# Keeping h in PSUM in the FFN part of a cross-attention + FP4 FFN kernel: three up banks, all roundings of h on VectorE

## The chip, the cores and the metric

One Trainium2 chip, 8 cores, each with its own 16 of the 128 sequences (1024 tokens, 8 tiles of 128 tokens); no core talks to another. The metric is the device time in microseconds of the slowest core. Engines below: TensorE (PE), VectorE (DVE), ScalarE (ACT), GpSimd (POOL), SyncE (SP, stores).

## The reference

x is (128, 64, 128), the context has the same shape. An attention block (mLSTM with gates, 8 heads of 16) is added to x, then an FFN with blockwise FP4 rounding. Only the FFN is touched:

```
def fp4_quant_dequant(x):              # blocks of 16 along the last dim
    xb = x.reshape(shape[:-1] + (shape[-1] // 16, 16))
    scale = max(max(abs(xb)) / 6.0, 1e-12)
    xn = xb / scale
    q = GRID[searchsorted(MID, abs(xn))] * sign(xn) * scale
def fp4_linear(x, w):  return quant(x) @ quant(w).T
gate = fp4_linear(x, w_gate)           # 128 -> 352
y = fp4_linear(x, w_up)                # 128 -> 352
h = silu(gate) * y
return fp4_linear(h, w_down)           # 352 -> 128
x = x + ffn(layernorm(x))
```

## The kernel before, in words

All engines run programs of their own, written out by hand as tables of (step, index), and wait for each other through semaphores. An engine works its table strictly in order. The tables are at L425 (GpSimd), L605 (ScalarE), L897 (VectorE) and L1113 (TensorE). x, weights and constants are loaded at the start; the attention part fills the first 50 us.

The FFN goes over 8 tiles t of 128 tokens; the last tile is cut in two parts (128 and 224 columns), so the parts are i = 0..8 (PARTS, L59). SBUF buffers of a tile come from rings of four (RING). The steps of a part are:

- gate_up (TensorE, L1057, L1060): gate into the bank GG, up into the bank GU. Both have two banks each, even and odd tiles. It waits until h of tile t-2 is made.
- silu_gate (ScalarE, L558): silu of the gate, PSUM to SBUF.
- h_product (VectorE, L836): h = silu x up, into SBUF. h_max (L842): largest of each block of 16, 22 values a row. h_wide (L848): scale from it. h_inverse (L854). h_scale (L863): hy = h x inverse.
- square_h (ScalarE, L567) and magic_h (L574): hsq and hw, from which the rounding step of each value comes.
- h_round (VectorE, L870): hs = hsq + hy + constant. For parts 0 and 1 GpSimd does it instead (h_round_early, L392: hs = hy + hw).
- h_grid (GpSimd, L414) and h_quant (L422): hg = hs - hw, hq = hg x scale. VectorE does both for the last tile's two parts (last_grid L879, last_quant L887).
- h_turn (TensorE, L1074): transposes of hq, three of 128 columns, into a bank HTR; copy_hqT (ScalarE, L580) takes them to SBUF.
- start_down (TensorE, L1086): puts x1 into the result's bank DN by a product with the identity. down (L1094): adds hq x w_down. Tiles use two DN banks in turn, and start_down(t) waits until result t-2 is copied out.
- copy_out (ScalarE, L585): result to SBUF. SyncE stores pairs of tiles, the last two alone (L297).

Before this, the rounding of x itself runs in four pairs of tiles u (x_max to x_round L828 on VectorE, x_grid L400, x_quant L406 on GpSimd), then x_turn (TensorE, L1046) and copy_xqT (ScalarE, L551) give the tiles for gate_up. keep_busy (L1101) issues matmuls on zeros whose results nobody reads; the table has five such places, of 4, 14, 2, 2 and 2. PSUM has eight banks; XTR is bank 4, DN banks 4 and 5, HTR banks 3 and 6, gate banks 0 and 7, up banks 1 and 2.

In TensorE's table of before the part around the change reads: x_turn 0, keep_busy 4, gate_up 0 and 1, start_down 0, keep_busy 14, x_turn 1, keep_busy 2, gate_up 2 and 3, keep_busy 2, x_turn 2, keep_busy 2, x_turn 3, gate_up 4, start_down 1, and from there gate_up 5 to 7, h_turn, down and start_down in turn. VectorE works two tiles at a time in part: h_product 2, h_max 2, h_product 3, h_wide 2 and so on, so that few instructions follow directly on the one whose result they need. At the end ScalarE's table has copy_out 2, magic_h 6, copy_out 3, copy_hqT 4, square_h 7, magic_h 7, copy_hqT 5, square_h 8, copy_out 4, magic_h 8, copy_out 5, copy_hqT 6, 7, 8, copy_out 6 and 7.

Of the kernel before, what the change touches and what calls it, by code (L numbers as in the profile page):

```python
# [65 lines left out]
def xattn_ffn(nc, x, ctxT, v2, pack, c16, wts, out):  # L66
    with ExitStack() as ctx:
# [233 lines left out]
        def _(pool):  # L301
# [85 lines left out]
            def h_round_early(i):  # L387

                pool.wait_ge(s_hw, i + 1)
                pool.wait_ge(s_hy, i + 1)  # L390
                t, cut = PARTS[i]
                g.tensor_tensor(hs[t % RING][:, cut], hy[t % RING][:, cut], hw[t % RING][:, cut], ALU.add  # L392
                                ).then_inc(s_hs_early, 1)

# [30 lines left out]
            for step, index in (  # L425
# [4 lines left out]
                    (x_grid, 2), (x_grid, 3), (x_quant, 2), (x_quant, 3), (h_round_early, 0), (h_grid, 0),  # L430
                    (h_round_early, 1), (h_quant, 0), (h_grid, 1), (h_grid, 2), (h_quant, 1), (h_grid, 3),
                    (h_quant, 2), (h_quant, 3), (h_grid, 4), (h_quant, 4), (h_grid, 5), (h_quant, 5), (h_grid, 6),
                    (h_quant, 6),
# [4 lines left out]
        def _(act):  # L438
# [166 lines left out]
            for step, index in (  # L605
# [9 lines left out]
                    (square_h, 0), (silu_gate, 3), (magic_h, 0), (copy_xqT, 2), (square_h, 1), (magic_h, 1),  # L615
                    (copy_xqT, 3), (silu_gate, 4), (square_h, 2), (magic_h, 2), (square_h, 3), (silu_gate, 5),
                    (magic_h, 3), (silu_gate, 6), (copy_hqT, 0), (square_h, 4), (silu_gate, 7), (magic_h, 4),
                    (silu_gate, 8), (copy_hqT, 1), (copy_out, 0), (copy_hqT, 2), (square_h, 5), (copy_out, 1),
                    (magic_h, 5), (copy_hqT, 3), (square_h, 6), (copy_out, 2), (magic_h, 6), (copy_out, 3),
                    (copy_hqT, 4), (square_h, 7), (magic_h, 7), (copy_hqT, 5), (square_h, 8), (copy_out, 4),  # L620
                    (magic_h, 8), (copy_out, 5), (copy_hqT, 6), (copy_hqT, 7), (copy_hqT, 8), (copy_out, 6),
# [568 lines left out]
```

## Time and profile before

| | us |
|---|---|
| median of three runs (81.34 to 82.71) | 81.72 |
| profiled execution: span of the slowest core, core 0 (its own time is not on record beside it) | 81.0 |
| spans of the eight cores | 79.1 to 81.0 |
| busy: PE 66.2, DVE 65.4, POOL 47.3, PEld 48.6, ACT 43.9 | |

The span goes from the first to the last instruction of a core in one execution taken by the profiler; the run's time has a little around it. In the rows PE is TensorE's matmuls, PEld its weight loads; L836 is line 836 of the kernel; "ps" is a PSUM bank; a matmul on fp32 data shows as several passes ("x2" for gate or up, "x6" for three chunks of down). A row's length holds the latency to the end of the write; the next instruction of the engine can start a little before it.

### The profile page before, as it was taken

What the parts mean: (1) busy time and instruction counts of PE and PEld (TensorE: products, weight loads), DVE (VectorE), ACT (ScalarE), POOL (GpSimd) and SP (SyncE); (2) the same over time, 40 slices, a digit from 0 to 9 for tenths busy, and PEclk for the clock granted to TensorE, in tenths of its full rate; (3) what the DMA queues carried; (4) which work ended last, traced back from release to release, by engine and by line L of the source; (5) the groups of instructions that cost most, each with busy time, mean ns of one, the idle gap of its engine ahead of it and who ended that gap; (6) DMA issues with size and microseconds to landing.
All of it is one profiled execution on the core that took longest, in us unless ns stands there. A gap on an engine that the chain in (4) does not pass through costs nothing.

```text
span 81.0 us, 1404 instructions; the slowest of 8 cores (79.1 to 81.0 us)
## 1 busy us (share of the span) xinstructions
PE 66.2 (82%) x423; PEld 48.6 (60%) x423; DVE 65.4 (81%) x189; ACT 43.9 (54%) x117; POOL 47.3 (58%) x67
## 2 busy tenths in 40 slices
PE   5980299998999979999449999999887397797780
PEld 2310299987777768887349465455535276666570
DVE  3799133069999996799999999989999999999800
ACT  6022053934157874932476759557876355678540
POOL 7932006930077899999833007549999997488000
PEclk9999999999999999999965569999999999999999
DMA  0979999000000000000000000000000000101102
GB/s 23 263 99 202 354 334 315 34 0 0 0 0 4 8 0 0 0 0 8 0 4 0 0 0 0 0 0 4 0 0 0 0 4 8 65 0 65 64 1 65
DMA packets 1879, 3.90 MB, mean 48 GB/s; under 512 B 208, under 2 KB 976, under 8 KB 1872
## 3 DMA queue, kind: packets, MB, share of 16 engines
q1 hardware_dynamic: 1872, 3.81, 16.8%
q8 instruction: 3, 0.05, 0.3%
q14 instruction: 4, 0.03, 0.1%
HBM read 3.29 MB, written 0.52 MB: 47 GB/s over the span
## 4 chain that ended last, share of the span: by engine, by line
PE 38%; DVE 36%; DMA 9%; issue 9%; ACT 3%; SPq 2%; DVEq 0%
DMA ctx_T<-ctxT 9%; PE ps L1101 6%; PE ps L982 5%; PE ps L946 4%; PE ps L1020 4%; DVE hsz L848 4%; PE ps L953 4%; DVE hs L870 4%; DVE hy L863 4%; DVE hmax L842 3%; DVE h L836 3%; DVE C L746 3%; PE ps L938 2%; PE ps L1057 2%; PE ps L1037 2%
## 5 line engine op out<-in xcount | busy, mean ns | idle before, releaser
L982 PE MATMUL ps<-qbd,kTm 128*128 128x256 f32 x32 | 10.2, 472 | 0.0
L1057 PE MATMUL ps<-wT,xqT 128*128 128x352 f32 x16 | 6.9, 517 | 2.2 <-DVE h L836 2.1
L414 POOL TENSOR_TENSOR hg<-hs,hw 128x352 bf16<-128x352 f32 x7 | 7.3, 1041 | 2.2 <-DVE hs L870 2.1
L400 POOL TENSOR_TENSOR xg<-xs,xw 128x256 bf16<-128x256 f32 x4 | 3.0, 758 | 9.1 <-DVE xs L828 9.1
L982 PEld LDWEIGHTS ps<-qbd,kTm 128*128 128x128 f32 x32 | 7.5, 247 | 1.3
L1020 PE MATMUL ps<-vbd,C 128*64 128x34 f32 x128 | 5.2, 235 | 2.7 <-DVE C L746 2.7
L1094 PE MATMUL ps<-wdT,hqT 128*128 128x128 f32 x48 | 6.5, 278 | 1.0 <-ACT hqT L580 1.0
L1020 PEld LDWEIGHTS ps<-vbd,C 128*64 128x64 f32 x128 | 4.6, 148 | 4.0 <-DVE C L746 3.4
L863 DVE TENSOR_TENSOR hy<-h,hinv 128x352 f32<-128x352 f32 (+2 forms) x9 | 6.9, 775 | 0.1
L567 ACT ACTIVATE hsq<-hy 128x352 bf16<-128x352 f32 (+2 forms) x9 | 4.2, 464 | 5.1 <-DVE hy L863 4.9
L946 PE MATMUL ps<-wkv,ctx_T 128*128 128x32 f32 x16 | 3.8, 392 | 3.7 <-DMA ctx_T<-ctxT 3.7
L1101 PE MATMUL ps<-warm 128*128 128x512 bf16 x24 | 6.9, 422 | 0.0
L322 POOL TENSOR_TENSOR vbd<-v_raw,v_mean 64x1024 f32<-64x1024 f32 x2 | 3.9, 1929 | 5.1 <-DVE v_mean L671 5.0
L1094 PEld LDWEIGHTS ps<-wdT,hqT 128*128 128x128 f32 x48 | 5.8, 192 | 1.4 <-issue 1.4
L946 PEld LDWEIGHTS ps<-wkv,ctx_T 128*128 128x128 f32 x16 | 3.7, 330 | 4.6 <-issue 4.6
L1060 PE MATMUL ps<-wT,xqT 128*128 128x352 f32 x16 | 6.4, 480 | 0.0
L422 POOL TENSOR_TENSOR hq<-hg,hsz 128x352 f32<-128x352 bf16 x7 | 6.2, 891 | 0.2
L932 PE MATMUL ps<-warm 128*128 128x512 bf16 x11 | 4.9, 629 | 1.0 <-DVE warm L630 1.0
L1057 PEld LDWEIGHTS ps<-wT,xqT 128*128 128x128 f32 x16 | 3.0, 209 | 4.3 <-issue 3.4
L746 DVE SCALAR_TENSOR_TENSOR C<-ps,D 128x512 f32<-128x512 f32 x8 | 5.2, 664 | 0.0
L500 ACT ACTIVATE D<-ps 128x512 f32<-128x512 f32 x8 | 4.7, 592 | 0.7 <-PE ps L1004 0.6
L558 ACT ACTIVATE silu<-ps 128x352 f32<-128x352 f32 (+2 forms) x9 | 3.7, 424 | 2.1 <-PE ps L1060 2.1
(132 smaller groups left out, 183.8 us busy)
## 6 DMA issues: line engine op xcount, KB each, us to landing
cb<-c SPq DMA_DIRECT2D x1, 904.0 KB, 10.6
wall<-wts SPq DMA_DIRECT2D x1, 576.0 KB, 11.6
x_all<-x SPq DMA_DIRECT2D x2, 256.0 KB, 3.2
ctx_T<-ctxT SPq DMA_DIRECT2D x2, 256.0 KB, 7.4
v_raw<-v SPq DMA_DIRECT2D x1, 512.0 KB, 8.3
out<-out_sb SPq DMA_DIRECT2D x3, 128.0 KB, 1.8
...
```

The lines of the kernel that those rows point to most:

```text
L414: g.tensor_tensor(hg[t % RING][:, cut], hs[t % RING][:, cut], hw[t % RING][:, cut], ALU.subtract).then_inc(s_hg, 1)
L422: g.tensor_tensor(hq_blocks(i), hg[t % RING][:, cut], of_blocks(hsz, i), ALU.mult).then_inc(s_hq, 1)
L746: v.scalar_tensor_tensor(out=C[t % RING][:].rearrange("p b a s -> p (b a s)"), in0=LG[t][:], scalar=DH ** -0.5, in1=D[t % RING][:].rearran ...
L863: v.tensor_tensor(hy[t % RING][:, cut], h[t % RING][:, cut], of_blocks(hinv, i), ALU.mult).then_inc(s_hy, 1)
L932: te.matmul(WARMUP[:], warm[:], warm[:].unsqueeze(1).broadcast_to([P, 4, P]), start=True, stop=True)
L946: te.matmul(GKV[:, t * G2:(t + 1) * G2], ctx_T[:, t * P:(t + 1) * P], wkv[:], start=True, stop=True).then_inc(s_gkv, 1)
L982: mm = te.matmul(LG[t][:, b2 * 256:(b2 + 1) * 256], kTm[:, b].rearrange("p h s -> p (h s)"), qbd[:, b].rearrange("p a s -> p (a s)"), star ...
L1020: mm = te.matmul(G[u][S * b2:S * b2 + S, at:at + H2 * (DH + 1)], C[t % RING][:, b2, a4, :], vbd[:, (2 * t + b2) * A4 + a4].rearrange("p h ...
L1057: te.matmul(GG[t][:, 0:I], xqT[:, t, :], wT[:, 0, 0:I], start=True, stop=True)
L1060: te.matmul(GU[t][:, 0:I], xqT[:, t, :], wT[:, 1, 0:I], start=True, stop=True).then_inc(s_gu, 1)
L1094: mm = te.matmul(DN[t], hqT[t % RING][:, c, :], wdT[:, c, :], start=False, stop=(c == 2))
L1101: te.matmul(HTR[0][:], warm[:], warm[:].unsqueeze(1).broadcast_to([P, 4, P]), start=True, stop=True)
```

## The change

h gets no SBUF buffer any more. The up product is written to one of three banks (1, 2, 0), one for each part, and h_product writes h over it, h_max its 22 maxima behind it in the same bank, and h_scale the scaled h over h. square_h and h_round read it there. Gate banks are 7 and 3, transposes go to 6 and 5, and the results of tiles 0 to 6 all use bank 4, the last one bank 7. gate and up count on semaphores of their own, so that silu waits for the gate alone; the gate waits for silu t-2, up i for rounding i-3. start_down(t) waits until result t-1 is copied out, for t up to 6. VectorE makes roundings 0 and 1 too; GpSimd's two early ones are gone. All four tables get a new order; keep_busy loses one of its places of 2, and start_down 0 goes behind x_turn 3. In the diff, of the tables only the new lines are shown.

```diff
@@ -152,11 +151,8 @@
-        h = [sb(f"h{i}", [P, IB, BLK]) for i in range(RING)]
-        hmax = sb("hmax", [P, T, IB])
...
-        hy = [sb(f"hy{i}", [P, IB, BLK]) for i in range(RING)]
@@ -188,10 +184,10 @@
-        GG = [ps[0 if t % 2 else 7] for t in range(T)]
-        GU = [ps[1 if t % 2 else 2] for t in range(T)]
-        HTR = [ps[6 if i % 2 else 3] for i in range(len(PARTS))]
-        DN = [ps[4 if t % 2 else 5][:, 0:P] for t in range(T)]
+        GG = [ps[3 if t % 2 else 7] for t in range(T)]
+        GU = [ps[(1, 2, 0)[t % 3]] for t in range(T)] + [ps[0]]
+        HTR = [ps[5 if i % 2 else 6] for i in range(len(PARTS))]
+        DN = [ps[7 if t == T - 1 else 4][:, 0:P] for t in range(T)]
@@ -223,12 +219,12 @@
-        s_gu, s_silu, s_h = sem("gate_up"), sem("silu_made"), sem("h_made")
+        s_gate, s_up, s_silu, s_h = sem("gate_made"), sem("up_made"), sem("silu_made"), sem("h_made")
...
-        s_xy_late, s_hs_early = sem("late_x_scaled"), sem("early_h_rounded")
+        s_xy_late = sem("late_x_scaled")
@@ -267,12 +263,13 @@
-        def wait_for_rounded(engine, i):
...
-            if i < H_EARLY:
-                engine.wait_ge(s_hs_early, i + 1)
-            else:
-                engine.wait_ge(s_hs, i + 1 - H_EARLY)
+        def h_bank(i):
...
+            return GU[i][:, columns(PARTS[i][1])].rearrange("p (b d) -> p b d", d=BLK)
...
+        def hmax_of(i):
+            cut = PARTS[i][1]
+            return GU[i][:, I + cut.start:I + cut.stop]
@@ -408,7 +397,7 @@
-                wait_for_rounded(pool, i)
+                pool.wait_ge(s_hs, i + 1)
@@ -427,10 +416,9 @@
+                    (x_grid, 2), (x_grid, 3), (x_quant, 2), (x_quant, 3), (h_grid, 0), (h_quant, 0), (h_grid, 1),
+                    (h_quant, 1), (h_grid, 2), (h_quant, 2), (h_grid, 3), (h_quant, 3), (h_grid, 4), (h_quant, 4),
+                    (h_grid, 5), (h_quant, 5), (h_grid, 6), (h_quant, 6),
@@ -553,18 +541,16 @@
-                act.wait_ge(s_gu, t + 1)
+                act.wait_ge(s_gate, t + 1)
...
-                if t >= RING + H_EARLY:
-                    act.wait_ge(s_hs, t + 1 - RING - H_EARLY)
-                if t >= RING:
-                    act.wait_ge(s_hw, t + 1 - RING)
-                a.activation(hsq[t % RING][:, cut], hy[t % RING][:, cut], ACT.Square, scale=ROOT).then_inc(s_hsq, 1)
+                wait(act, s_hs, t + 1 - RING)
+                wait(act, s_hw, t + 1 - RING)
+                a.activation(hsq[t % RING][:, cut], h_bank(i), ACT.Square, scale=ROOT).then_inc(s_hsq, 1)
@@ -612,13 +598,13 @@
+                    (square_h, 0), (magic_h, 0), (square_h, 1), (magic_h, 1), (silu_gate, 3), (copy_xqT, 2),
+                    (square_h, 2), (magic_h, 2), (copy_xqT, 3), (silu_gate, 4), (square_h, 3), (magic_h, 3),
+                    (silu_gate, 5), (copy_hqT, 0), (square_h, 4), (magic_h, 4), (silu_gate, 6), (copy_hqT, 1),
+                    (copy_out, 0), (square_h, 5), (magic_h, 5), (silu_gate, 7), (silu_gate, 8), (copy_hqT, 2),
+                    (copy_out, 1), (square_h, 6), (magic_h, 6), (copy_hqT, 3), (copy_out, 2), (square_h, 7),
+                    (magic_h, 7), (copy_hqT, 4), (square_h, 8), (magic_h, 8), (copy_out, 3), (copy_hqT, 5),
+                    (copy_out, 4), (copy_hqT, 6), (copy_hqT, 7), (copy_out, 5), (copy_hqT, 8), (copy_out, 6),
@@ -832,20 +818,19 @@
-                wait(dve, s_hy, t + 1 - RING)
-                v.tensor_tensor(h[t % RING][:, cut].rearrange("p b d -> p (b d)"), silu[t % RING][:, columns(cut)],
-                                GU[t][:, columns(cut)], ALU.mult).then_inc(s_h, 1)
+                dve.wait_ge(s_up, i + 1)
+                up = GU[i][:, columns(cut)]
+                v.tensor_tensor(up, silu[t % RING][:, columns(cut)], up, ALU.mult).then_inc(s_h, 1)
...
-                v.tensor_reduce(hmax[:, t, cut], h[t % RING][:, cut], AX.X, ALU.max, apply_absolute_value=True
-                                ).then_inc(s_hmax, 1)
+                v.tensor_reduce(hmax_of(i), h_bank(i), AX.X, ALU.max, apply_absolute_value=True).then_inc(s_hmax, 1)
...
-                v.tensor_scalar(hsz[:, t, cut], hmax[:, t, cut], TO_ZERO / 6.0, 1e-12, ALU.mult, ALU.max
+                v.tensor_scalar(hsz[:, t, cut], hmax_of(i), TO_ZERO / 6.0, 1e-12, ALU.mult, ALU.max
@@ -857,23 +842,19 @@
-                if t >= RING:
-                    wait_for_rounded(dve, t - RING)
-                wait(dve, s_hsq, t + 1 - RING)
-                v.tensor_tensor(hy[t % RING][:, cut], h[t % RING][:, cut], of_blocks(hinv, i), ALU.mult
-                                ).then_inc(s_hy, 1)
+                v.tensor_tensor(h_bank(i), h_bank(i), of_blocks(hinv, i), ALU.mult).then_inc(s_hy, 1)
...
-                                       in1=hy[t % RING][:, cut], op0=ALU.add, op1=ALU.add).then_inc(s_hs, 1)
+                                       in1=h_bank(i), op0=ALU.add, op1=ALU.add).then_inc(s_hs, 1)
...
-                wait_for_rounded(dve, i)
+                dve.wait_ge(s_hs, i + 1)
@@ -910,14 +891,14 @@
+                    (h_product, 2), (h_round, 0), (h_max, 2), (h_round, 1), (h_wide, 2), (h_inverse, 2),
+                    (h_scale, 2), (h_product, 3), (h_max, 3), (h_wide, 3), (h_round, 2), (h_inverse, 3),
+                    (h_scale, 3), (h_product, 4), (h_max, 4), (h_wide, 4), (h_round, 3), (h_inverse, 4),
+                    (h_scale, 4), (h_product, 5), (h_max, 5), (h_wide, 5), (h_round, 4), (h_inverse, 5),
+                    (h_scale, 5), (h_product, 6), (h_max, 6), (h_wide, 6), (h_round, 5), (h_inverse, 6),
+                    (h_scale, 6), (h_product, 7), (h_max, 7), (h_product, 8), (h_wide, 7), (h_round, 6),
+                    (h_inverse, 7), (h_scale, 7), (h_max, 8), (h_wide, 8), (h_inverse, 8), (h_scale, 8),
+                    (h_round, 7), (last_grid, 7), (last_quant, 7), (h_round, 8), (last_grid, 8), (last_quant, 8),
@@ -1051,13 +1032,20 @@
+                    pe.wait_ge(s_c, T - 2)
...
+                    pe.wait_ge(s_exp, T - 1)
+                wait(pe, s_silu, t - 1)
+                te.matmul(GG[t][:, 0:I], xqT[:, t, :], wT[:, 0, 0:I], start=True, stop=True).then_inc(s_gate, 1)
+                if t == 1:
+                    pe.wait_ge(s_wev, 3)
+                if t == 2:
...
-                wait(pe, s_h, t - 1)
-                te.matmul(GG[t][:, 0:I], xqT[:, t, :], wT[:, 0, 0:I], start=True, stop=True)
-                if t == 0:
-                    pe.wait_ge(s_wev, 3)
-                te.matmul(GU[t][:, 0:I], xqT[:, t, :], wT[:, 1, 0:I], start=True, stop=True).then_inc(s_gu, 1)
+                for i, (tile, cut) in enumerate(PARTS):
+                    if tile == t:
+                        wait(pe, s_hs, i - 2)
+                        te.matmul(GU[i][:, columns(cut)], xqT[:, t, :], wT[:, 1, columns(cut)], start=True, stop=True
+                                  ).then_inc(s_up, 1)
@@ -1066,8 +1054,6 @@
-                    pe.wait_ge(s_exp, T)
-                if i == 1:
@@ -1076,11 +1062,10 @@
-                if t == 0:
-                    pe.wait_ge(s_att, U - 1)
-                if t == 1:
-                    pe.wait_ge(s_xev, U)
-                wait(pe, s_out, t - 1)
+                pe.wait_ge(s_xev, U)
+                wait(pe, s_out, t if t < T - 1 else 0)
+                if t == T - 1:
+                    pe.wait_ge(s_silu, T - 1)
@@ -1096,9 +1081,9 @@
-                pe.wait_ge(s_exp, T - 1)
+                pe.wait_ge(s_att, U - 1)
...
-                    te.matmul(HTR[0][:], warm[:], warm[:].unsqueeze(1).broadcast_to([P, 4, P]), start=True, stop=True)
+                    te.matmul(HTR[1][:], warm[:], warm[:].unsqueeze(1).broadcast_to([P, 4, P]), start=True, stop=True)
@@ -1115,12 +1100,12 @@
+                    (keep_busy, 14), (x_turn, 1), (keep_busy, 2), (gate_up, 2), (keep_busy, 2), (x_turn, 2),
+                    (gate_up, 3), (x_turn, 3), (start_down, 0), (gate_up, 4), (h_turn, 0), (gate_up, 5),
+                    (h_turn, 1), (down, 0), (gate_up, 6), (h_turn, 2), (start_down, 1), (down, 1), (gate_up, 7),
+                    (h_turn, 3), (start_down, 2), (down, 2), (h_turn, 4), (start_down, 3), (down, 3), (h_turn, 5),
+                    (start_down, 4), (down, 4), (h_turn, 6), (start_down, 5), (start_down, 7), (down, 5),
+                    (h_turn, 7), (start_down, 6), (down, 6), (h_turn, 8), (down, 7), (down, 8),
```

## Rows read from the trace of the kernel before

**Rows 1.** The page's part 2: 40 slices of the span, granted clock in tenths

```profile
PEclk9999999999999999999965569999999999999999
```

**Rows 2.** Spans of the cores, with the mean granted clock

```profile
core 0: 81.0 us, clock 0.958
```

**Rows 3.** Chain of waits, core 0: start us, us, what

```profile
49.68 3.02 PE ps L1101 x14
```

**Rows 4.** VectorE's groups by form, 48 to 81 us: line, tiles, count | busy, mean ns

```profile
L863 DVE TENSOR_TENSOR hy<-h,hinv 128x352 f32<-128x352 f32 x7 | 5.7, 832 | 0.0
L870 DVE SCALAR_TENSOR_TENSOR hs<-hsq,hy 128x352 f32<-128x352 bf16 x5 | 3.6, 721 | 0.0
...
L836 DVE TENSOR_TENSOR h<-silu,ps 128x352 f32<-128x352 f32 x7 | 3.4, 502 | 0.0
L848 DVE TENSOR_SCALAR hsz<-hmax 128x22 f32<-128x22 f32 x7 | 3.3, 471 | 0.0
```

**Rows 5.** Timeline of VectorE, core 0: start us, us, engine, line, operation, tiles, count

```profile
53.67 0.84 DVE L828 SCALAR_TENSOR_TENSOR xs<-xsq,xy 128x256 f32<-128x256 bf16 x1 [0.24 <-ACT xsq L542]
...
54.87 1.70 DVE L863 TENSOR_TENSOR hy<-h,hinv 128x352 f32<-128x352 f32 x2
56.49 0.51 DVE L836 TENSOR_TENSOR h<-silu,ps 128x352 f32<-128x352 f32 x1
...
57.90 0.17 DVE L848 TENSOR_SCALAR hsz<-hmax 128x22 f32<-128x22 f32 x1
...
58.95 0.51 DVE L863 TENSOR_TENSOR hy<-h,hinv 128x352 f32<-128x352 f32 x1
59.39 0.28 DVE L854 RECIPROCAL hinv<-hsz 128x22 f32<-128x22 f32 x1
59.70 0.94 DVE L863 TENSOR_TENSOR hy<-h,hinv 128x352 f32<-128x352 f32 x1
60.56 0.51 DVE L836 TENSOR_TENSOR h<-silu,ps 128x352 f32<-128x352 f32 x1
...
62.76 0.90 DVE L848 TENSOR_SCALAR hsz<-hmax 128x22 f32<-128x22 f32 x1
...
69.38 0.27 DVE L836 TENSOR_TENSOR h<-silu,ps 128x128 f32<-128x128 f32 x1
```

**Rows 6.** Timeline of GpSimd, core 0

```profile
61.24 2.37 POOL L414 TENSOR_TENSOR hg<-hs,hw 128x352 bf16<-128x352 f32 x2
```

**Rows 7.** ScalarE's groups by form, 48 to 81 us

```profile
L567 ACT ACTIVATE hsq<-hy 128x352 bf16<-128x352 f32 x7 | 3.5, 497 | 4.4 <-DVE hy L863 4.2
...
L558 ACT ACTIVATE silu<-ps 128x352 f32<-128x352 f32 x7 | 3.1, 459 | 2.1 <-PE ps L1060 2.1
...
L551 ACT ACTIVATE xqT<-ps 128x256 f32<-128x256 f32 x3 | 1.1, 375 | 1.2 <-PE ps L1046 1.2
```

**Rows 8.** Timeline of VectorE, core 1

```profile
52.52 0.76 DVE L828 SCALAR_TENSOR_TENSOR xs<-xsq,xy 128x256 f32<-128x256 bf16 x2
```

**Rows 9.** Timeline of TensorE, core 0

```profile
41.56 1.07 PE L1020 MATMUL ps<-vbd,C 128*64 128x34 f32 x16 [2.15 <-DVE C L746]
...
46.03 1.38 PE L1057 MATMUL ps<-wT,xqT 128*128 128x352 f32 x2
...
64.22 0.83 PE L1057 MATMUL ps<-wT,xqT 128*128 128x352 f32 x2 [1.25 <-DVE h L836]
...
69.54 0.49 PE L1086 MATMUL ps<-x,pk 128*128 128x128 f32 x2 [0.60 <-ACT out_sb L585]
69.86 1.50 PE L1094 MATMUL ps<-wdT,hqT 128*128 128x128 f32 x12
...
73.07 0.83 PE L1094 MATMUL ps<-wdT,hqT 128*128 128x128 f32 x6
```

**Rows 10.** Timeline of ScalarE, core 0

```profile
74.75 0.38 ACT L574 ACTIVATE hw<-hsq 128x224 f32<-128x224 bf16 x1
...
78.73 0.28 ACT L585 ACTIVATE out_sb<-ps 128x128 f32<-128x128 f32 x1 [0.39 <-PE ps L1094]
```

More of the change, by code:

```diff
@@ L59 @@
 PARTS = [(t, slice(0, IB)) for t in range(T - 1)] + [(T - 1, slice(0, P // BLK)), (T - 1, slice(P // BLK, IB))]
-H_EARLY = 2
 U_EARLY = 2
@@ L385, in x_scale_late @@
                                 ).then_inc(s_xy_late, 1)
[L387 to L393, printed above, removed]
             def x_grid(u):
@@ L429, in _ @@
                     (x_grid, 0), (x_quant, 0), (x_grid, 1), (x_scale_late, 2), (x_quant, 1), (x_scale_late, 3),
[L430 to L433, printed above, removed]
+                    (x_grid, 2), (x_grid, 3), (x_quant, 2), (x_quant, 3), (h_grid, 0), (h_quant, 0), (h_grid, 1),
+                    (h_quant, 1), (h_grid, 2), (h_quant, 2), (h_grid, 3), (h_quant, 3), (h_grid, 4), (h_quant, 4),
+                    (h_grid, 5), (h_quant, 5), (h_grid, 6), (h_quant, 6),
             ):
@@ L614, in _ @@
                     (square_x, 2), (magic_x, 2), (copy_xqT, 1), (square_x, 3), (magic_x, 3), (silu_gate, 2),
[L615 to L621, printed above, removed]
+                    (square_h, 0), (magic_h, 0), (square_h, 1), (magic_h, 1), (silu_gate, 3), (copy_xqT, 2),
[5 more added lines that the diff above has]
+                    (copy_out, 4), (copy_hqT, 6), (copy_hqT, 7), (copy_out, 5), (copy_hqT, 8), (copy_out, 6),
                     (copy_out, 7),
@@ L912, in _ @@
                     (x_round, 3), (h_wide, 1), (h_inverse, 0), (h_inverse, 1), (h_scale, 0), (h_scale, 1),
-                    (h_product, 2), (h_max, 2), (h_product, 3), (h_wide, 2), (h_max, 3), (h_inverse, 2),
-                    (h_wide, 3), (h_scale, 2), (h_inverse, 3), (h_scale, 3), (h_product, 4), (h_round, 2),
-                    (h_max, 4), (h_round, 3), (h_wide, 4), (h_product, 5), (h_inverse, 4), (h_max, 5),
-                    (h_scale, 4), (h_wide, 5), (h_product, 6), (h_inverse, 5), (h_round, 4), (h_max, 6),
-                    (h_scale, 5), (h_wide, 6), (h_product, 7), (h_inverse, 6), (h_product, 8), (h_round, 5),
-                    (h_scale, 6), (h_max, 7), (h_max, 8), (h_wide, 7), (h_wide, 8), (h_inverse, 7), (h_round, 6),
-                    (h_scale, 7), (h_inverse, 8), (h_scale, 8), (h_round, 7), (last_grid, 7), (last_quant, 7),
-                    (h_round, 8), (last_grid, 8), (last_quant, 8),
+                    (h_product, 2), (h_round, 0), (h_max, 2), (h_round, 1), (h_wide, 2), (h_inverse, 2),
[6 more added lines that the diff above has]
+                    (h_round, 7), (last_grid, 7), (last_quant, 7), (h_round, 8), (last_grid, 8), (last_quant, 8),
             ):
@@ L1117, in _ @@
                     (turn_weights, 1), (turn_weights, 2), (x_turn, 0), (keep_busy, 4), (gate_up, 0), (gate_up, 1),
-                    (start_down, 0), (keep_busy, 14), (x_turn, 1), (keep_busy, 2), (gate_up, 2), (gate_up, 3),
-                    (keep_busy, 2), (x_turn, 2), (keep_busy, 2), (x_turn, 3), (gate_up, 4), (start_down, 1),
-                    (gate_up, 5), (gate_up, 6), (h_turn, 0), (gate_up, 7), (h_turn, 1), (down, 0), (h_turn, 2),
-                    (down, 1), (h_turn, 3), (start_down, 2), (start_down, 3), (down, 2), (down, 3), (h_turn, 4),
-                    (start_down, 4), (start_down, 5), (h_turn, 5), (down, 4), (down, 5), (h_turn, 6), (h_turn, 7),
-                    (start_down, 6), (start_down, 7), (h_turn, 8), (down, 6), (down, 7), (down, 8),
+                    (keep_busy, 14), (x_turn, 1), (keep_busy, 2), (gate_up, 2), (keep_busy, 2), (x_turn, 2),
[4 more added lines that the diff above has]
+                    (h_turn, 7), (start_down, 6), (down, 6), (h_turn, 8), (down, 7), (down, 8),
             ):
```

## The prediction

> **What bounds the kernel now.** Times "at 54.87" are those of core 0's trace. I read the 40 slices first: TensorE's granted clock falls only early, in slices 21 to 24 [rows 1], and is full in the whole part that the change touches. Then the cores: core 0 is the slowest [rows 2]. The profiled execution has no time of its own on record but its span, 81.01 us; the median of the three runs is 81.72, 0.71 above, and I carry that 0.71 along. The chain of waits runs through TensorE's 14 filler matmuls (49.68 to 52.70) [rows 3] and then on VectorE from tile to tile, up to its last instruction; one transpose, ScalarE's copy, the last down product, a copy out and the store follow.
>
> VectorE is busy, but not with computing. By its groups [rows 4] the scaling of h takes 832 ns, the rounding 721, the tiny block scale (22 numbers) 471. The timeline [rows 5] shows the same scaling at 0.51 us and the block scale at 0.17. The long ones lie under GpSimd: while it makes two hg from 61.24 to 63.61 [rows 6], a block scale started at 62.76 takes 0.90 and ends at 63.66, with GpSimd. The product silu x up, with one operand in PSUM, means 502 ns over seven, never stretched [rows 4]. So VectorE stands still beside GpSimd when both of its inputs lie in SBUF, and in the small tensor-scalar; not where one input is in PSUM.
>
> **Step 1, what a tile costs on VectorE afterwards.** Product, maximum, block scale, scaling and rounding each get an operand in PSUM. I take their unheld lengths: an instruction of 352 columns 0.51; the next starts 0.07 before its end if independent (58.95 to 59.39: 0.44), 0.03 behind its end if it needs the result (0.28 at 59.39, the next at 59.70), so 0.54 [rows 5]. Tile in the new order: product 0.54, maximum 0.54, block scale 0.09, rounding of the tile before 0.44, inverse 0.31 (59.39 to 59.70), scaling 0.44: 2.36 us. Before, products 4 and 7 stood at 60.56 and 69.38, 2.94 a tile [rows 5].
>
> No VectorE row of before writes PSUM. The nearest: the product reading PSUM (0.51 at 56.49) against the scaling all in SBUF (0.51 at 58.95), no difference [rows 5]; ScalarE's silu from PSUM 459 ns against its square from SBUF 497 [rows 7]. I take 0 and keep 0.04 either way: over the 37 instructions from scaling 0 to scaling 8 (9 scalings, 7 each of products, maxima, block scales, roundings) that is 1.5 us up or down.
>
> The Trainium skill, Perfetto Trace Analysis, section "Optimizing Scalar/DVE Operations", gives about 125 ns of access overhead for VectorE on PSUM against 60 on SBUF, and speaks against this change. By it 30 instructions (products read PSUM already) would pay 65 ns each, an estimate of 1.95 us, and the sum below would be 83.0; in the reading row there is no such difference, so the sum goes by the row.
>
> **Step 2, the entry.** The start of result 0 (two passes, 0.22) no longer stands before the fillers, so transpose x1 comes 0.22 earlier, and the last x rounding, which waited 0.24 on ScalarE and then 0.43 under GpSimd (0.84 instead of 0.41) [rows 5], follows its forerunner at once, as on core 1, where the pair takes 0.76 [rows 8]: it ends near 53.77, not 54.51. The block scale after it isn't held. Scaling 0 starts at 54.13 instead of 54.87. If GpSimd still gets in first, nothing of this 0.74 comes.
>
> **Step 3, tiles 2 to 4.** VectorE now also makes roundings 0 and 1, which GpSimd made. From 54.13: two scalings 0.88, product 2, rounding 0, maximum 2, rounding 1 at 0.44 each, block scale 0.20, inverse 0.31: scaling 2 runs from 57.28 to 57.79, product 3 starts at 57.72. VectorE could begin product 4 at 60.08. It can't: start of result 0 waits for the last x copy, which ScalarE makes behind square 2 and magic 2, and gate 4 is queued behind it on TensorE, and silu 4 behind both. From 57.79: square 0.53, magic 0.53 (taken like the square), copy 0.28 (0.38 less overlap) [rows 7], start of result 0.07 + 0.32, gate 0.83, silu 0.03 + 0.46 [rows 7, 9]: product 4 at 60.85, a stall of 0.77 and 0.29 later than before, though three roundings are done already. GpSimd loses 2 x 1.1 us of work and isn't late: it needs under 1.9 a tile.
>
> **Step 4, to the last magic.** Products 5, 6, 7 at 2.36 each: product 7 at 67.93. In between silu 5, 6, 7 come 0.2 to 0.8 ahead of their products, by 2.40 us of TensorE a tile (four passes of 352 at 0.30, three transposes 0.33, start 0.22, six down passes 0.67: a pass of 128 is 0.11, as 12 of them take 0.67 more than 6 [rows 9]). Then product 7 0.30, maximum 7 0.20, product 8 0.24, block scale 0.08, rounding 6 0.44, inverse 0.23, scaling 7 0.20, maximum 8 0.40, block scale 0.19, inverse 0.25: scaling 8 at 70.46; 0.42 for it, 0.42 for its square: magic 8 at 71.30. Before it was at 74.75 [rows 10]: 3.45 earlier.
>
> **Step 5, what is late next.** Results 0 to 6 now share one bank: start t waits until result t-1 is copied out, and ScalarE's order puts copy out 3 behind magic 8. So after 71.30 five results are still to come, four of them in one chain. Copy out 3 starts at 71.60. To copy out 4: copy 0.27, 0.06, start 0.32 (69.54 to 69.86), six passes 0.83, 0.03 [rows 9]: 1.51. To copy out 5: 0.27 + 0.06 + 0.32, start 7 in between 0.22, down 5's issue 0.67, transpose 7 0.30, its copy ahead in ScalarE's queue 0.20: 2.04. To the end: 0.27 + 0.06 + 0.32 + 0.67, transpose 8 0.41, copy 0.38, 0.15, four passes 0.61, 0.03, copy out 0.28 [rows 10]: 3.18. Last copy ends at 71.60 + 6.73 = 78.33, before at 79.01 [rows 10]. From magic 8 that is 7.03 against 4.26: 2.77 of the 3.45 are given back. The store and its end (79.01 to 81.01) stay.
>
> **Sum.** 81.01 - 0.68 = 80.33 span, + 0.71 = 81.0 us.
>
> **The rivals.**
> - *The whole gain arrives.* If the queue behind magic 8 keeps its old 4.26 us, because results are copied out earlier than I read the order, the time is 81.72 - 3.45 = 78.3. For it: VectorE is the chain up to its last instruction. Against: start t's wait and ScalarE's order are in the code. 0.12.
> - *TensorE's clock falls inside the h part (slower).* Before, a gap of 2.15 us ahead of 41.56 went before the fall to 0.5; the longest gap in the h part, 1.25, before none [rows 1, 9]. After the change TensorE has nothing from the last x transpose (about 57.5) to start of result 0 (59.2): 1.7 us, between the two. At the lower level, 1.2 GHz, two gate passes took 1.38 instead of 0.83 with the latency in it [rows 9], so 2.40 us a tile become about 4.8, against VectorE's 2.36. One such tile is +2.5: 83.5. It decides once the fall lasts longer than a third of a tile, since silu 5 has 0.8 of slack. 0.13.
> - *In-place work in a PSUM bank runs at half rate (slower).* Product and scaling now read and write one bank. Nothing in the trace shows it or excludes it: at most 0.44 more each for 12 full ones and 0.6 for the parts, 87. 0.04.
> - *The change doesn't free VectorE*: operands in PSUM are still held by GpSimd. Then only the tail is longer: 81.7 + 2.8 = 84.5. The product's 502 ns speak against it. 0.03.
> - *The page's 65 ns*, above: 83.0. 0.08.
>
> **How the numbers follow.** Forecast 0.60, centred at 81.0, with 1.5 either way: 79.5 to 82.5. A measurement of this kernel tells about 2% from no change: faster is under 80.1, slower over 83.35. Of the forecast's 0.60, 0.10 lies under 80.1 and 0.04 over 83.35. Faster 0.10 + 0.12 = 0.22; slower 0.04 + 0.13 + 0.04 + 0.03 = 0.24; within 0.54. The range reaches down to the forecast's end, 79.5, and up to the clock's 83.5; outside are the arrived gain, the half rate and the held operands, 0.19.
>
> **What would show it.** Step 1: groups of scaling and rounding near 510 ns, the block scale under 200, a tile in 2.4 us. Step 2: scaling 0 some 0.7 nearer to product 0 than the 3.59 of before. Step 3: VectorE idle before product 4 until silu 4, some 0.8. Step 4: magic 8 some 3.4 earlier. Step 5: in the chain of waits ScalarE's copies out and TensorE's starts alternate at the end, and from magic 8 to the last copy's end 7 us. Wrong: VectorE rows that write PSUM above 0.55 (step 1); a clock under 1.0 after 57 (the clock); from magic 8 to the end under 5 us (step 5).

## The result, and the profile after

The changed kernel takes 82.78 us (median of four, 82.70 to 83.42) against 81.89 for the kernel before (median of four as well): ratio 1.0114, 95% interval 1.0057 to 1.0171. It is slower by 0.9 us; the forecast was 81.0, 0.7 faster. The range, 79.5 to 83.5, held it; the sign was wrong.

Spans and granted clock of the changed kernel; now core 5 is the slowest, where it was core 0 [rows 2]:

```profile
core 5: 81.0 us, clock 0.874
```

VectorE's groups after, core 5, 48 to 81 us, to be held against [rows 4]: line, tiles, count | busy, mean ns.

```profile
L828 DVE TENSOR_REDUCE ps<-ps 128x22 f32<-128x352 f32 x7 | 3.6, 528 | 0.1
L845 DVE TENSOR_TENSOR ps<-ps,hinv 128x352 f32<-128x352 f32 x7 | 3.6, 526 | 0.2
L851 DVE SCALAR_TENSOR_TENSOR hs<-hsq,ps 128x352 f32<-128x352 bf16 x7 | 3.6, 509 | 0.0
L823 DVE TENSOR_TENSOR ps<-silu,ps 128x352 f32<-128x352 f32 x7 | 3.5, 520 | 0.7 <-PE ps L1047 0.7
...
L833 DVE TENSOR_SCALAR hsz<-ps 128x22 f32<-128x22 f32 x7 | 1.2, 176 | 0.1
```

The held instructions are gone: scaling 832 to 526 ns, rounding 721 to 509, block scale 471 to 176. The product, which now writes PSUM, went from 502 to 520. GpSimd gained as well; before, its hg took 1041 ns and its hq 891. Its groups from the page of after:

```profile
L403 POOL TENSOR_TENSOR hg<-hs,hw 128x352 bf16<-128x352 f32 x7 | 6.5, 929 | 2.8 <-DVE hs L851 2.8
...
L411 POOL TENSOR_TENSOR hq<-hg,hsz 128x352 f32<-128x352 bf16 x7 | 5.5, 784 | 0.6
```

None of this made the kernel end earlier. VectorE's timeline, core 5, against [rows 5]:

```profile
50.95 0.93 DVE L823 TENSOR_TENSOR ps<-silu,ps 128x352 f32<-128x352 f32 x2
...
53.85 0.93 DVE L845 TENSOR_TENSOR ps<-ps,hinv 128x352 f32<-128x352 f32 x2
...
60.61 0.53 DVE L823 TENSOR_TENSOR ps<-silu,ps 128x352 f32<-128x352 f32 x1 [0.73 <-PE ps L1047]
...
67.85 0.29 DVE L823 TENSOR_TENSOR ps<-silu,ps 128x128 f32<-128x128 f32 x1
```

Cores enter the h part at different times (product 0 starts at 49.36 to 50.95 us here), and their mean granted clocks differ too (0.874 to 0.979). From the start of product 0 on, though, the eight cores of a kernel agree to 0.03 us, except a core whose last x rounding is late, or whose clock falls in the h part (c1 and c2 below). So I compare times after product 0. In the kernel before, core 0 is such a late core; this is core 5 of that kernel, like the other seven: products 0 and 7, magic 8 and the last copy out.

```profile
50.01 0.89 DVE L836 TENSOR_TENSOR h<-silu,ps 128x352 f32<-128x352 f32 x2
...
67.83 0.28 DVE L836 TENSOR_TENSOR h<-silu,ps 128x128 f32<-128x128 f32 x1
...
73.19 0.38 ACT L574 ACTIVATE hw<-hsq 128x224 f32<-128x224 bf16 x1
...
77.17 0.28 ACT L585 ACTIVATE out_sb<-ps 128x128 f32<-128x128 f32 x1 [0.39 <-PE ps L1094]
```

In the changed kernel product 7 is at 67.85 - 50.95 = 16.90, and a tile takes 2.41; before, product 7 was at 67.83 - 50.01 = 17.82. For the end, ScalarE's timeline of the changed kernel, core 5, against [rows 10]:

```profile
68.00 0.30 ACT L571 ACTIVATE out_sb<-ps 128x128 f32<-128x128 f32 x1
...
69.89 0.28 ACT L571 ACTIVATE out_sb<-ps 128x128 f32<-128x128 f32 x1 [0.33 <-PE ps L1079]
...
71.33 0.39 ACT L560 ACTIVATE hw<-hsq 128x224 f32<-128x224 bf16 x1
71.75 0.28 ACT L571 ACTIVATE out_sb<-ps 128x128 f32<-128x128 f32 x1
...
73.62 0.28 ACT L571 ACTIVATE out_sb<-ps 128x128 f32<-128x128 f32 x1 [1.05 <-PE ps L1079]
...
78.77 0.28 ACT L571 ACTIVATE out_sb<-ps 128x128 f32<-128x128 f32 x1 [0.69 <-PE ps L1079]
```

Magic 8 starts 20.38 after product 0; on seven of the eight cores of before it was 23.18 (core 0, with its late x rounding, 23.47). That is 2.80 us won. The last copy ends at 79.05, 28.10 after product 0; before it was 27.44. From magic 8 to the end it is 7.72 us instead of 4.26: 3.46 us lost, 0.66 more than was won. The copies out 1, 2, 3, 4 follow each other by 1.89, 1.86, 1.87 us (5 and 6 by 2.15 and 2.03), and that is TensorE and ScalarE in turn. The chain of waits, core 5 (start, us, what):

```profile
71.72 0.33 PE ps L1060 x3
72.04 0.09 issue
72.13 0.47 PE ps L1071 x2
72.60 0.04 issue
72.65 0.94 PE ps L1079 x6
73.58 0.33 PE ps L1060 x3
```

One round is: copy out 0.28, 0.10, start (L1071) 0.52 until its down begins, down (L1079) 0.94, 0.03 to the next copy: 1.87. VectorE is not in the chain of waits after 57.5.

### The profile page after: what moved, and what is told of

The parts are those of the page before. It is cut to its first block, busy times and chain, and to the rows that moved or that the text cites. A ratio compares the mean times of both kernels' runs of the same rounds, so it can differ in the third digit from the quotient of the medians.

```text
span 81.0 us, 1407 instructions; the slowest of 8 cores (79.4 to 81.0 us)
## 1 busy us (share of the span) xinstructions
PE 65.1 (80%) x423; PEld 48.1 (59%) x423; DVE 60.7 (75%) x191; ACT 44.3 (55%) x117; POOL 43.2 (53%) x65
## 4 chain that ended last, share of the span: by engine, by line
PE 48%; DVE 29%; DMA 9%; issue 5%; ACT 4%; SPq 2%; DVEq 0%
DMA ctx_T<-ctxT 9%; PE ps L1079 8%; PE ps L963 5%; PE ps L1071 4%; PE ps L927 4%; PE ps L1001 4%; PE ps L934 4%; DVE C L732 3%; PE ps L1060 3%; PE ps L1047 3%; PE ps L1039 3%; PE ps L919 2%; PE ps L1018 2%; DVE wmax L715 2%; DVE ps L823 2%
## 5 line engine op out<-in xcount | busy, mean ns | idle before, releaser
L1079 PE MATMUL ps<-wdT,hqT 128*128 128x128 f32 x48 | 7.5, 288 | 0.7 <-ACT hqT L566 0.3
L403 POOL TENSOR_TENSOR hg<-hs,hw 128x352 bf16<-128x352 f32 x7 | 6.5, 929 | 2.8 <-DVE hs L851 2.8
L1079 PEld LDWEIGHTS ps<-wdT,hqT 128*128 128x128 f32 x48 | 6.0, 191 | 1.8 <-PE ps L1071 1.0
L1039 PE MATMUL ps<-wT,xqT 128*128 128x352 f32 x16 | 6.2, 466 | 0.1
L1047 PE MATMUL ps<-wT,xqT 128*128 128x352 f32 (+2 forms) x18 | 6.1, 432 | 0.0
L1086 PE MATMUL ps<-warm 128*128 128x512 bf16 x22 | 5.8, 401 | 0.0
L411 POOL TENSOR_TENSOR hq<-hg,hsz 128x352 f32<-128x352 bf16 x7 | 5.5, 784 | 0.6
L566 ACT ACTIVATE hqT<-ps 128x384 f32<-128x384 f32 (+2 forms) x9 | 4.1, 451 | 2.7 <-PE ps L1060 2.6
L553 ACT ACTIVATE hsq<-ps 128x352 bf16<-128x352 f32 (+2 forms) x9 | 3.9, 431 | 2.9 <-DVE ps L845 2.9
L1071 PE MATMUL ps<-x,pk 128*128 128x128 f32 x16 | 3.5, 309 | 2.4 <-ACT xqT L539 1.1
L823 DVE TENSOR_TENSOR ps<-silu,ps 128x352 f32<-128x352 f32 (+2 forms) x9 | 4.2, 479 | 0.7 <-PE ps L1047 0.7
```

The costliest lines, as they stand in the source:

```text
L411: g.tensor_tensor(hq_blocks(i), hg[t % RING][:, cut], of_blocks(hsz, i), ALU.mult).then_inc(s_hq, 1)
L823: v.tensor_tensor(up, silu[t % RING][:, columns(cut)], up, ALU.mult).then_inc(s_h, 1)
L1039: te.matmul(GG[t][:, 0:I], xqT[:, t, :], wT[:, 0, 0:I], start=True, stop=True).then_inc(s_gate, 1)
L1047: te.matmul(GU[i][:, columns(cut)], xqT[:, t, :], wT[:, 1, columns(cut)], start=True, stop=True).then_inc(s_up, 1)
L1071: te.matmul(DN[t], ident, x1[:, t, :], start=True, stop=False).then_inc(s_dn0, 1)
L1079: mm = te.matmul(DN[t], hqT[t % RING][:, c, :], wdT[:, c, :], start=False, stop=(c == 2))
```

## The experiments

Three theories stood after this. Mine: the end is set by the results' single bank, in rounds of 1.87 us from copy out 1 to copy out 4 and the longer ones behind them, and half a microsecond of such a round passes between a start and its down product, which waits for the start's end. The prediction's: the results are late because copy out 3 stands behind magic 8. A third: VectorE's path still sets the end. All times in the table are us after product 0, from the timelines of cores without a late x rounding and without a fall of the clock.

| kernel | product 4 | magic 8 | copy out 3 | end of last copy | ratio to before (interval) |
|---|---|---|---|---|---|
| before | 8.98 | 23.18 | 20.38 | 27.44 | 1 |
| after | 9.66 | 20.39 | 20.80 | 28.10 | 1.0114 (1.0057 to 1.0171) |
| a1, late banks | 9.66 | 20.39 | 20.69 | 26.21 | 0.9845 (0.9744 to 0.9947) |
| a2, and starts ahead | 9.66 | 20.39 | 20.69 | 25.17 | 0.9756 (0.9680 to 0.9832) |
| a3, copy out 3 earlier | 9.66 | 21.36 | 20.80 | 28.10 | 1.0108 (1.0067 to 1.0149) |
| a4, more on VectorE | 9.66 | 21.00 | 21.29 | 28.57 | 1.0185 (1.0119 to 1.0250) |
| b1, gate 4 first | 8.85 | 19.69 | 20.11 | 27.41 | 0.9992 (0.9950 to 1.0034) |
| b3, a2 and b1 | 8.84 | 19.65 | 19.94 | 24.42 | 0.9652 (0.9569 to 0.9734) |
| c1, a2 with maxima in SBUF | 10.26 | 21.28 | 21.58 | 26.06 | 0.9982 (0.9944 to 1.0021) |
| c2, a2 with scaled h in SBUF | 9.78 | 20.71 | 21.00 | 25.48 | 0.9750 (0.9675 to 0.9825) |
| d1, b3 with transpose 8 ahead | 8.84 | 19.64 | 19.93 | 23.83 | 0.9520 (0.9458 to 0.9583) |
| d2, before with one bank | 8.98 | 24.72 | 21.66 | 30.05 | 1.0304 (1.0239 to 1.0369) |

**a1: take the single bank away.**

```diff
-        DN = [ps[7 if t == T - 1 else 4][:, 0:P] for t in range(T)]
+        DN = [ps[(4, 4, 7, 3, 4, 7, 3, 4)[t]][:, 0:P] for t in range(T)]
...
-                wait(pe, s_out, t if t < T - 1 else 0)
-                if t == T - 1:
+                wait(pe, s_out, (0, 1, 0, 0, 2, 3, 4, 5)[t])
+                if t == 2:
...
+                if t == 3:
+                    pe.wait_ge(s_silu, T + 1)
...
-                    (start_down, 4), (down, 4), (h_turn, 6), (start_down, 5), (start_down, 7), (down, 5),
-                    (h_turn, 7), (start_down, 6), (down, 6), (h_turn, 8), (down, 7), (down, 8),
+                    (start_down, 4), (down, 4), (h_turn, 6), (start_down, 5), (down, 5),
+                    (h_turn, 7), (start_down, 6), (start_down, 7), (down, 6), (h_turn, 8), (down, 7), (down, 8),
```

> The changed kernel with other banks for the results: tiles 0, 1, 4, 7 in bank 4, tiles 2 and 5 in bank 7, tiles 3 and 6 in bank 3 (free once the last gates are read), and start 7 behind start 6; nothing else moved. My theory: after the change the end is set by the chain of results in one bank (copy out, start, down, copy out: 1.87 us each from copy out 1 on), so with three banks the last copy comes about 2 us sooner: ratio to before 0.985 to 0.992, against 1.011 of the change. Rival (VectorE or ScalarE's order sets the end, the bank doesn't): ratio stays within 0.3% of 1.011.

Measured 0.9845, just under the band I gave; the last copy ends 1.89 us sooner, with VectorE's products and magic 8 as they were. That is my theory's 2 us, and the first place where the won time shows. Start 7's new place behind start 6 is part of this number; it was not tried alone.

**a2: starts one down product earlier.**

```diff
-                    (h_turn, 3), (start_down, 2), (down, 2), (h_turn, 4), (start_down, 3), (down, 3), (h_turn, 5),
...
+                    (h_turn, 3), (start_down, 2), (start_down, 3), (down, 2), (h_turn, 4), (start_down, 4), (down, 3),
...
```

> As the one before, and each start from 3 on stands one down product earlier in TensorE's order, so that down doesn't wait for its own start's end. My theory: a start directly ahead of its down costs 0.52 us instead of the 0.2 to 0.3 of its passes; taken away six times, another 0.8 to 1.5 us: ratio 0.97 to 0.98, from magic 8 to the last copy's end under 5.2 us instead of 7.72. Rival (start ahead of down costs only its passes): no more than 0.3 us below the one before.

Measured 0.9756 and 1.04 us below a1; from magic 8 to the end 4.78. All three are inside the bands given. The ratio alone does not part a2 from a1, as the intervals overlap; the timelines do. TensorE's timeline shows the term by itself. In a1, core 0, where no copy out is waited for, a down begins 0.45 us behind its own start:

```profile
66.90 0.39 PE L1073 MATMUL ps<-x,pk 128*128 128x128 f32 x2
67.35 0.94 PE L1081 MATMUL ps<-wdT,hqT 128*128 128x128 f32 x6
```

In a2, core 3, where down waits for a start that ended long ago, it is 0.22:

```profile
69.81 0.39 PE L1073 MATMUL ps<-x,pk 128*128 128x128 f32 x2
70.03 0.83 PE L1081 MATMUL ps<-wdT,hqT 128*128 128x128 f32 x6
```

The changed kernel holds the same contrast. Its downs wait for a count of starts, and start 7 stands ahead of start 6, so down 6 finds its count reached before its own start runs. On core 5 it begins 0.29 us behind that start, where down 4 begins 0.52 behind its own (72.13 to 72.65):

```profile
76.14 0.46 PE L1071 MATMUL ps<-x,pk 128*128 128x128 f32 x2 [0.58 <-issue]
76.43 0.83 PE L1079 MATMUL ps<-wdT,hqT 128*128 128x128 f32 x6
```

**a3: copy out 3 ahead of square 8.**

```diff
-                    (magic_h, 7), (copy_hqT, 4), (square_h, 8), (magic_h, 8), (copy_out, 3), (copy_hqT, 5),
+                    (magic_h, 7), (copy_hqT, 4), (copy_out, 3), (square_h, 8), (magic_h, 8), (copy_hqT, 5),
```

> The changed kernel with copy out 3 ahead of square 8 and magic 8 in ScalarE's order. The prediction's step 5 had copy out 3 held by magic 8: then the end comes 0.7 us earlier, ratio 1.003. My theory now: down 3 itself ends only at 71.7, so copy out 3 starts when it did and the ratio stays 1.011 (within 0.2%), while square 8 comes about 1 us later and nothing hangs on it. If VectorE's part sets the end: 1 us later, 1.02.

Measured 1.0108, the end at 28.10 to the hundredth, with magic 8 0.97 later. ScalarE, core 1, waits for the down product with copy out 3 first in its queue:

```profile
72.02 0.28 ACT L571 ACTIVATE out_sb<-ps 128x128 f32<-128x128 f32 x1 [0.70 <-PE ps L1079]
```

So the prediction's reason for the late results was wrong: ScalarE's order did not hold copy out 3, its down product did.

**a4: more work for VectorE.**

```diff
+                if i >= 4:
+                    v.reciprocal(spare[:, t, cut], hsz[:, t, cut])
                 v.reciprocal(hinv[:, t, cut], hsz[:, t, cut]).then_inc(s_hinv, 1)
```

> The changed kernel with a second, useless inverse of 22 numbers (0.2 us each) on VectorE ahead of the inverse of parts 4 to 8, on its path each time, 1.0 us in all; it leaves out nothing. My theory: VectorE no longer sets the time, ratio 1.011, at most 0.2 us more. Rival (VectorE is still the bound): 1.0 us more, ratio 1.023.

Neither expectation held in the timeline: magic 8 comes 0.61 later (an extra inverse costs 0.15 a tile, not 0.2), the end 0.47 later. The ratio, 1.0185, has an interval that holds the rival's 1.023 and overlaps that of the changed kernel. The table says why: copy out 3 cannot start before magic 8 + 0.30. In the changed kernel that is 20.69, where a1 and a2 indeed have it, and the bank's chain has it at 20.80. The bank binds by 0.11 us only; of 0.61 us, about what exceeds 0.11 comes through. VectorE and ScalarE's order are the bound right behind the chain.

**b1: gate and up 4 ahead of start 0.**

```diff
-                    (gate_up, 3), (x_turn, 3), (start_down, 0), (gate_up, 4), (h_turn, 0), (gate_up, 5),
+                    (gate_up, 3), (x_turn, 3), (gate_up, 4), (start_down, 0), (h_turn, 0), (gate_up, 5),
```

> The changed kernel with gate and up 4 ahead of start 0 in TensorE's order, nothing else. The stall of VectorE ahead of product 4 (0.73 us) comes from start 0, which waits for the last x copy; this should take 0.7 to 0.8 us out of product 4 and magic 8 (20.39 after product 0 becomes 19.6). Since the one-bank chain hangs on copy out 1, and that on gate 7, which comes earlier too, the end should follow by 0.4 to 0.8 us: ratio 1.002 to 1.006 instead of 1.011. Rival: the chain of results hangs on something else, the end stays at 28.10 after product 0.

Product 4 comes 0.81 sooner, magic 8 0.70, the end 0.69: the chain hangs on the gates, as expected. The ratio, 0.9992, is below what I gave for it, but its interval reaches to 1.0034. **b3** joins it with a2:

> Three late banks, starts ahead, and gate 4 ahead of start 0. VectorE's path is the bound here, so product 4's 0.7 to 0.8 us should come through in full: from product 0 to the end of the last copy 24.4 us instead of 25.17, ratio to before 0.965 to 0.97.

24.42 and 0.9652, both as expected.

**c1 and c2: is it the operands' place that frees VectorE?** c1 puts the 22 maxima back into SBUF (h_max writes, h_wide reads `hmax`), c2 the scaled h (`hy`), so that rounding again reads two SBUF tiles and ScalarE's square reads SBUF. Both stand on top of a2.

```diff
+        hmax = sb("hmax", [P, T, IB])
...
-            cut = PARTS[i][1]
-            return GU[i][:, I + cut.start:I + cut.stop]
+            t, cut = PARTS[i]
+            return hmax[:, t, cut]
```

> Three late banks and starts ahead (25.17 us from product 0 to the end), but the block maxima go to SBUF again, so that the block scale has input and output in SBUF as before the change. If the held instructions of before were held by GpSimd because of SBUF-only operands, the block scale's mean goes from 176 ns back to 350 to 500 and VectorE's path is 0.9 to 2 us longer; if the stretch came from something else in the old order, it stays under 200 ns and the time is that of the two edits alone.

```diff
-                a.activation(hsq[t % RING][:, cut], h_bank(i), ACT.Square, scale=ROOT).then_inc(s_hsq, 1)
+                a.activation(hsq[t % RING][:, cut], hy[t % RING][:, cut], ACT.Square, scale=ROOT).then_inc(s_hsq, 1)
...
-                v.tensor_tensor(h_bank(i), h_bank(i), of_blocks(hinv, i), ALU.mult).then_inc(s_hy, 1)
+                wait(dve, s_hs, t + 1 - RING)
+                wait(dve, s_hsq, t + 1 - RING)
+                v.tensor_tensor(hy[t % RING][:, cut], h_bank(i), of_blocks(hinv, i), ALU.mult).then_inc(s_hy, 1)
...
-                                       in1=h_bank(i), op0=ALU.add, op1=ALU.add).then_inc(s_hs, 1)
+                                       in1=hy[t % RING][:, cut], op0=ALU.add, op1=ALU.add).then_inc(s_hs, 1)
```

> Three late banks and starts ahead, but the scaled h goes to SBUF (h itself stays in PSUM), so that the rounding has both inputs in SBUF again and the scaling has one in PSUM. Held-by-operands theory: rounding means 650 to 800 ns instead of 509, scaling stays near 520, GpSimd's hg becomes longer than 930; time 0.8 to 2 us above the two edits alone. Rival (it was both writing and reading SBUF on VectorE in general): scaling too is stretched.

VectorE's groups, core 3, first c1:

```profile
L834 DVE TENSOR_SCALAR hsz<-hmax 128x22 f32<-128x22 f32 x7 | 2.4, 338 | 0.1
```

then c2, with GpSimd's hg:

```profile
L854 DVE SCALAR_TENSOR_TENSOR hs<-hsq,hy 128x352 f32<-128x352 bf16 x7 | 4.1, 592 | 0.0
...
L848 DVE TENSOR_TENSOR hy<-ps,hinv 128x352 f32<-128x352 f32 x7 | 3.5, 519 | 0.2
```

```profile
L404 POOL TENSOR_TENSOR hg<-hs,hw 128x352 bf16<-128x352 f32 x7 | 6.8, 971 | 2.3 <-DVE hs L854 2.3
```

Only the instruction whose operands went back to SBUF became long: the block scale 176 to 338 ns, the rounding 509 to 592; the scaling, with one operand in PSUM, stayed at 519. The long ones lie under GpSimd again. Of c1's seven full block scales on core 0 four take 0.18 us or less, one 0.26 and two 0.70; one of the last two, 58.27 to 58.97, ends with GpSimd's hq, 58.15 to 58.94:

```profile
58.27 0.70 DVE L834 TENSOR_SCALAR hsz<-hmax 128x22 f32<-128x22 f32 x1
...
58.15 0.79 POOL L412 TENSOR_TENSOR hq<-hg,hsz 128x352 f32<-128x352 bf16 x1
```

The direction is the theory's, both sizes are below the bands I gave (350 and 650), and in c2 the end moves by 0.31, not 0.8, while its ratio, 0.9750, cannot be told from a2's. In the new order the two engines meet less often: from tile 4 on, none of c1's full block scales is long. The Trainium skill, SBUF — State Buffer, section "SBUF: two separate sides", describes this as a lock: a VectorE instruction in a two-port mode, or with two SBUF inputs against a GpSimd instruction that reads SBUF, and the GpSimd instruction exclude each other; the one that starts first keeps the ports for its whole length. These traces agree: VectorE's instruction ends with GpSimd's above, and GpSimd's hg takes 971 ns in c2 and took 1041 before, against 929 in the changed kernel.

c1 costs more than its 0.89 us of path (its ratio is 0.0226 above a2's, about 1.9 us), and what its trace shows beside that path is one of the prediction's rivals. On five of its eight cores (1, 3, 5, 6, 7) TensorE's clock falls inside the h part. Windows of core 5: stretch, its length, busy us of PE, PEld, DVE, ACT, POOL with counts, granted clock, DMA:

```profile
58.00:59.00 1.00, 0.21 (x1) 0.21 (x2) 0.97 (x2) 0.74 (x2) 0.92 (x2) 1.00 0.00 0
59.00:60.00 1.00, 1.00 (x4) 0.75 (x4) 0.97 (x4) 0.00 (x0) 0.46 (x2) 0.52 0.00 0
60.00:61.00 1.00, 1.00 (x3) 0.50 (x3) 0.35 (x1) 0.39 (x2) 0.92 (x2) 0.50 0.00 0
61.00:62.00 1.00, 1.00 (x5) 0.64 (x4) 0.15 (x1) 0.92 (x3) 0.45 (x1) 0.50 0.00 0
```

Its TensorE, and that of the changed kernel's core 5, ahead of start 0:

```profile
58.79 0.60 PE L1074 MATMUL ps<-x,pk 128*128 128x128 f32 x2 [1.53 <-ACT xqT L540]
59.19 1.38 PE L1040 MATMUL ps<-wT,xqT 128*128 128x352 f32 x2
```

```profile
58.83 0.49 PE L1071 MATMUL ps<-x,pk 128*128 128x128 f32 x2 [1.13 <-ACT xqT L539]
59.15 0.76 PE L1039 MATMUL ps<-wT,xqT 128*128 128x352 f32 x2
```

In c1 the gap is 1.53 us, and a gate takes 1.38 instead of 0.76; core 5 ends 27.48 after product 0, 1.42 more than core 0, which had a gap of 1.52 and no fall. In the changed kernel the gap is 1.13 and none of the eight cores fell. In c2 it is 1.24 on seven cores, without a fall; core 6, with a late x rounding, has 2.13, and its clock fell.

**d1: transpose 8 ahead of down 6, on top of b3.**

```diff
-                    (h_turn, 7), (start_down, 7), (down, 6), (h_turn, 8), (down, 7), (down, 8),
+                    (h_turn, 7), (start_down, 7), (h_turn, 8), (down, 6), (down, 7), (down, 8),
```

> Late banks, starts ahead, gate 4 first (24.42 us from product 0 to the end), and transpose 8 ahead of down 6 in TensorE's order. There the chain of waits at the end is TensorE's own queue: transpose 8 is issued at 72.32 behind down 6, though its input is ready over 1 us before. Expected 0.4 to 0.6 us less, 23.8 to 24.0 after product 0, ratio to before 0.958 to 0.963. If VectorE's last quantisation is the bound there, nothing changes.

23.83 after product 0, as expected, 0.59 less; the ratio, 0.9520, is a little lower than given. At 78.18 us, against 82.15 for the kernel before in the same round, this version beats both kernels. Its chain of waits ends in TensorE's queue without a gap (core 0):

```profile
72.16 0.22 PE ps L1073 x2
72.39 0.22 PE ps L1060 x2
72.61 1.35 PE ps L1081 x12
73.96 0.02 issue
73.98 0.28 ACT out_sb L571
```

**d2: the kernel before with one bank alone.** Results 0 to 6 in bank 5, the last in 4; starts 1 to 4 and 6 directly ahead of their downs (start 7 stands between start 5 and down 5), each waiting for the copy out of the result before.

```diff
-        DN = [ps[4 if t % 2 else 5][:, 0:P] for t in range(T)]
+        DN = [ps[4 if t == T - 1 else 5][:, 0:P] for t in range(T)]
...
-                wait(pe, s_out, t - 1)
+                wait(pe, s_out, t if t < T - 1 else 0)
...
+                    (start_down, 1), (down, 1), (h_turn, 3), (start_down, 2), (down, 2), (start_down, 3), (down, 3),
+                    (h_turn, 4), (start_down, 4), (down, 4), (h_turn, 5), (start_down, 5), (start_down, 7), (down, 5),
+                    (h_turn, 6), (h_turn, 7), (start_down, 6), (down, 6), (h_turn, 8), (down, 7), (down, 8),
```

> The kernel before with one part of the change alone: results 0 to 6 in one bank (5), the last in bank 4, each start directly ahead of its down and waiting for the copy out of the result before; everything else as before. My theory: where results come in pairs (2 and 3, 4 and 5, 6 and 7 stood 0.55 to 0.75 us apart) the pair is now 1.9 us apart, and ScalarE's queue waits with it: 0.8 to 1.5 us more at the end (27.44 after product 0 becomes 28.2 to 28.9), ratio 1.01 to 1.018. Rival (one bank costs only beside the faster VectorE): under 0.3 us, ratio under 1.004.

1.0304, and 2.61 us more at the end: the right sign, but well above the 0.8 to 1.5 expected. ScalarE, core 4, shows where the rest comes from:

```profile
72.48 0.28 ACT L585 ACTIVATE out_sb<-ps 128x128 f32<-128x128 f32 x1 [1.19 <-PE ps L1094]
72.81 0.49 ACT L580 ACTIVATE hqT<-ps 128x384 f32<-128x384 f32 x1
73.19 0.30 ACT L567 ACTIVATE hsq<-hy 128x128 bf16<-128x128 f32 x1
```

Copy out 3 waits 1.19 us for its down product at the head of ScalarE's queue, and square 7, which VectorE needs, stands behind it: magic 8 is 1.54 later. In a queue that is worked in order a late result delays the work of other parts too. What this order costs apart from the bank was not tried alone.

## Why the prediction was wrong

Sizes against the prediction's steps, after product 0 (51.28 in the prediction):

- *Step 1, a tile on VectorE:* 2.36 expected, 2.41 measured. Mechanism right (c1, c2). Leaving PSUM access at 0 was 0.05 a tile too little: products 502 to 520 ns, maxima near 528. By the Trainium skill, Perfetto Trace Analysis, section "Optimizing Scalar/DVE Operations" (125 ns on PSUM against 60 on SBUF), the maximum would have grown by 65 ns; it grew by 24, from 504 to 528. The measurement decides: the page's figure is too high for this instruction.
- *Step 2, the entry:* scaling 0 at 2.85 expected, 2.90 measured. Right for core 0; the other seven had no late x rounding to lose (3.38 before), so for them the step was worth 0.48, not 0.74.
- *Step 3:* product 3 at 6.44 expected and measured; product 4 at 9.57, measured 9.66, with the stall, 0.77 expected and 0.73 measured, behind start 0 and silu 4. b1 shows it to be that.
- *Step 4:* magic 8 at 20.02, measured 20.39, 0.37 late: 0.09 at product 4, 0.16 over the three tiles to product 7, 0.12 in the last tile's two parts.
- *Step 5 is the one that failed.* From magic 8 to the end 7.03 was expected, 7.72 measured, and the reason given was not the right one. The terms: start 0.32 to its down, measured 0.52; six down passes 0.83, measured 0.94; copy to start 0.06, measured 0.10. The 0.32 came from [rows 9], where the down behind that start belonged to an earlier result, whose start had long ended. In the new order downs 1 to 4 stand directly behind their own starts and wait for them, so the start's whole latency is paid. A round is then 1.87 instead of 1.51, and the chain reaches back to copy out 1, so that copy out 3 is late by the chain (a3), not by magic 8. The 0.69 is 0.12 up to copy out 3, 0.36 in the round to copy out 4, 0.11 and 0.10 in what follows. That one bank makes starts and copies out alternate, and that most of the gain is given back there, the step had right.
- *The sum:* -0.68 expected. To it come 0.37 up to magic 8, 0.69 behind it, and 0.29 because core 0 of before was the one core with a late x rounding: +0.67, which is the 0.66 of the traces. Step 5's miss alone takes the forecast gain to nothing; the other two terms make it a loss. The measured 0.93 (0.47 to 1.40) agrees. That the time lies within the range is luck: the forecast's own band ended at 82.5, and the range went up to 83.5 for a fall of the clock, which did not come.

Of the rivals, the whole gain arriving was not the case here; with the bank and the order of a2, 2.27 of the 2.80 us arrive (27.44 to 25.17). Half-rate PSUM work and held PSUM operands are excluded by the groups. The clock did not fall in this kernel, where the gap ahead of start 0 was 1.13 us and not the 1.7 forecast; it fell on five cores of c1, where it cost 1.17 to 1.47 us, against the 2.5 given.

What stays open: why the clock falls on five of eight cores and not on the other three with the same gap (1.52 to 1.53 us), and how much of the change's other parts (gate and up on semaphores of their own, roundings 0 and 1 on VectorE) each brings; they were not tried alone. Nor was the new order of the tables, in which the engines meet less often, tried with all operands left in SBUF: how much of VectorE's gain is the operands' place and how much the order stays open.
